# Attention loop of a two-layer model: second maximum scores ahead of the first weighted sum on TensorE, output normalised two batches at a time

**Trace summary.** The page is one execution under the profiler, slowest core; times in us unless marked ns, Lnnn a source line. Parts: engine busy times, 40 slices in busy tenths (PEclk is TensorE's granted clock), DMA queues, the critical chain, the costliest instruction groups (busy, mean ns, idle before and its releaser), DMA issues.

```text
span 330.9 us, 8183 instructions
## 1 busy us (share of the span) xinstructions
PE 281.8 (85%) x2892; PEld 155.0 (47%) x2892; DVE 253.5 (77%) x657; ACT 183.4 (55%) x291; POOL 182.9 (55%) x364
## 2 busy tenths in 40 slices
PE   2879999899988687878787878799668999999994
PEld 1444444454444345454545454556435454454441
DVE  5479999898899948887878787888875667666542
ACT  3355677687767456767676767667444233333330
POOL 7241876996994848484848585753254432223300
PEclk9999999999999859999999999999996999999998
DMA  7940000330330004343344434340000000111112
GB/s 241 312 88 1 3 1 3 103 95 2 100 100 2 4 4 114 96 126 85 95 116 111 103 90 120 81 129 9 4 8 2 0 10 22 34 33 32 32 32 63
DMA packets 26216, 21.55 MB, mean 65 GB/s; under 512 B 4385, under 2 KB 25537, under 8 KB 25921
## 3 DMA queue, kind: packets, MB, share of 16 engines
q1 hardware_dynamic: 25600, 20.11, 22.9%
q10 hardware_dynamic: 576, 0.94, 0.9%
HBM read 4.26 MB, written 2.10 MB: 19 GB/s over the span
## 4 chain that ended last, share of the span: by engine, by line
PE 44%; DVE 26%; POOL 12%; issue 12%; ACT 5%; POOLq 0%; DVEq 0%
PE psum L274 37%; DVE mx L886 11%; DVE hid L832 3%; POOL q_rest L1009 2%; POOL q_part L1011 2%; PE psum L432 2%; ACT q_f L678 1%; ACT v_pad L673 1%; POOL xn_tile L1070 1%; PE psum L458 1%; DVE projT L905 1%; PE psum L621 1%; POOL m_rest L1035 1%; PE psum L533 1%; PE psum L466 1%
## 5 line engine op out<-in xcount | busy, mean ns | idle before, releaser
L886 DVE TENSOR_REDUCE mx<-psum 128x8 f32<-128x1024 f32 x64 | 76.1, 1191 | 21.7 <-PE psum L274 21.7
L717 ACT ACTIVATE probs<-psum 128x1024 f32<-128x1024 f32 x64 | 65.3, 1023 | 30.2 <-PE psum L274 29.9
L274 PE MATMUL psum<-w_early,h0T 128*128 128x512 f32 x128 | 69.4, 627 | 0.0
L750 ACT ACTIVATE g_act<-psum,w_late 128x512 f32<-128x512 f32 x32 | 22.0, 687 | 45.5 <-PE psum L274 45.5
L274 PE MATMUL psum<-probs,v_pad 128*32 128x128 f32 x1024 | 42.9, 288 | 1.6 <-DVE o_turn L893 1.2
L274 PE MATMUL psum<-q_st,k_st 64*128 64x128 bf16 x512 | 26.2, 224 | 10.3 <-DVE mx L886 9.9
L274 PEld LDWEIGHTS psum<-probs,v_pad 128*32 128x32 f32 x1024 | 25.6, 112 | 18.5 <-issue 10.8
L274 PE MATMUL psum<-h2T,w_late 128*128 128x512 f32 x64 | 31.3, 605 | 0.0
L274 PE MATMUL psum<-g_act,w_late 128*128 128x512 f32 x64 | 28.8, 592 | 0.0
L700 ACT ACTIVATE hrnd<-hid,qscale 128x512 f32<-128x512 f32 x32 | 23.0, 720 | 8.6 <-DVE qscale L858 8.0
L694 ACT ACTIVATE gate<-psum,rstd 128x512 f32<-128x512 f32 x32 | 22.0, 687 | 9.6 <-PE psum L274 9.0
(11 more groups left out here) (125 smaller groups left out, 548.3 us busy)
## 6 DMA issues: line engine op xcount, KB each, us to landing
q_st<-q_part SPq DMA_DIRECT2D x48, 128.0 KB
k_st<-k_part SPq DMA_DIRECT2D x48, 128.0 KB, 2.4
x_tok<-x SPq DMA_DIRECT2D x8, 256.0 KB, 8.8
out<-out_t SPq DMA_DIRECT2D x8, 256.0 KB, 2.3
w_late<-late SPq DMA_DIRECT2D x1, 1159.5 KB, 9.6
w_early<-early ACTq DMA_DIRECT2D x3, 256.0 KB, 6.1
k_st<-k_st SPq DMA_DIRECT2D x4, 128.0 KB, 5.1
q_st<-q_st SPq DMA_DIRECT2D x4, 128.0 KB
```

The source lines that it names most:

```text
L274: return nc.tensor.matmul(o, w, m, start=start, stop=stop, skip_group_check=shares)
L717: nc.scalar.activation(probs[:, n % 3, :, :, :].rearrange("p f j q -> p (f j q)"), psum[:, pair[0]:pair[1] + 1, :].rearrange("p a b -> p ( ...
L750: nc.scalar.activation(g_act[:, f, :], bank(2 + f % 2), ACT.Gelu_apprx_tanh, bias=wl("b_f1")[:, f:f + 1]).then_inc(c_gelu[f], 1)
L886: v.tensor_reduce(mx[:, c % 2, :, r, :], psum[:, pair[0]:pair[1] + 1, :].rearrange("p f (j k) -> p f j k", j=4), X_AXIS, ALU.max, negate=T ...
```

**Old kernel.**

| quantity | value |
|---|---|
| median of 3 runs | 336.07 us (336.05 to 336.29) |
| span of the profiled execution | 330.9 us |
| TensorE matmul busy | 281.8 us (85%) |
| VectorE busy | 253.5 us (77%) |
| ScalarE busy | 183.4 us (55%) |
| GpSimd busy | 182.9 us (55%) |
| VectorE maximum reduces (L886), 64 | 76.1 us busy, 21.7 us idle before them |
| exponentials (L717), 64 | 65.3 us busy, 30.2 us idle before them |

**Reference program.**

```python
h = _layernorm(x) * g1[:, None, :] + b1[:, None, :]
qkv = h @ W_qkv.T + b_qkv
q, k, v = jnp.split(qkv, 3, axis=-1)
# each (B, P, NH, DH) -> (B, NH, P, DH), B = 32, P = 128, NH = 16, DH = 8
scores = jnp.einsum('bhqd,bhkd->bhqk', q, k) / math.sqrt(DH)
attn = jax.nn.softmax(scores, axis=-1)
o = jnp.einsum('bhqk,bhkd->bhqd', attn, v)
o = o.transpose(0, 2, 1, 3).reshape(B, P, H)
o = o @ W_o.T + b_o
x = res1 + o * a1[:, None, :]
# then a second layernorm and an MLP (128 -> 512 -> 128) with a residual
```

**Modification.** On TensorE, the maximum scores of the second half of batch b+3 are issued ahead of the weighted sum of the first half of batch b and ahead of the transpose of the maxima. The weighted sums of an even and an odd batch now lie side by side in bank 0 (columns 0, 128, 256 and 384), and the turn, the reciprocal, the multiplication and the turn back each handle two batches: the turn in even steps, ahead of the first maxima; the reciprocal in odd steps; the multiplication in odd steps; the turn back in odd steps, behind the second maxima. The three tiles double in size.

```diff
--- before.py
+++ after.py
@@ -223,9 +223,9 @@
         m_part = sb("m_part", [P, 2, 2, 4, SLOTS], BF16)
         m_T = sb("m_T", [HROWS, 2, P], BF16)
         probs = sb("probs", [P, 3, 2, 4, P])
-        o_turn = sb("o_turn", [P, NH // 2, 32])
-        rinv = sb("rinv", [P, NH // 2, 2])
-        o_norm = sb("o_norm", [P, NH // 2, 2, DH])
+        o_turn = sb("o_turn", [P, NH, 32])
+        rinv = sb("rinv", [P, NH, 2])
+        o_norm = sb("o_norm", [P, NH, 2, DH])
 
         projT = sb("projT", [D, GRP, P])
         xc = sb("xc", [P, GRP, D])
@@ -404,14 +404,18 @@
                 g, s = b // GRP, b % GRP
                 pe.wait_ge(b_exp, 2 * b + r + 1)
                 if r == 0:
-                    pe.wait_ge(b_turn, b) if b else pe.wait_ge(a_h0T, B)
+                    if b == 0:
+                        pe.wait_ge(a_h0T, B)
+                    elif b % 2 == 0:
+                        pe.wait_ge(b_turn, b // 2)
                     if s == 0:
                         pe.wait_ge(shared_set, SHARED["v", g] + 1)
+                at = (2 * r + b % 2) * P
                 for f in range(2):
                     i = f + 2 * r
                     for j in range(4):
                         rows = slice(VW * j, VW * (j + 1))
-                        last = mm(bank(AV_BANK)[rows, r * P:(r + 1) * P], v_pad[:, g % 2, s, j, WINDOW[i]:WINDOW[i] + VW],
+                        last = mm(bank(AV_BANK)[rows, at:at + P], v_pad[:, g % 2, s, j, WINDOW[i]:WINDOW[i] + VW],
                                   probs[:, (2 * b + r) % 3, f, j, :], i == 0, f == 1, True)
                 last.then_inc(b_av, 1)
 
@@ -445,7 +449,7 @@
                 last.then_inc(shared_mm, 1)
 
             def output_projection(g, n):
-                pe.wait_ge(b_norm, GRP * (g + 1))
+                pe.wait_ge(b_norm, GRP // 2 * (g + 1))
                 if g:
                     pe.wait_ge(c_proj, g)
                 mm(bank(n), wl("wo"), tile_cols(feat, GRP * g, GRP)).then_inc(c_proj_mm, 1)
@@ -489,12 +493,12 @@
                     project(*late_proj(b))
                 if b in FRONT:
                     front(*FRONT[b])
+                if pre:
+                    max_scores(b + LEAD, 1)
                 if on:
                     weigh(b, 0)
                 if 0 <= b + LEAD - 1 < B:
                     transpose_max(b + LEAD - 1)
-                if pre:
-                    max_scores(b + LEAD, 1)
                 if b in FRONT_END:
                     front(*FRONT_END[b])
 
@@ -886,18 +890,20 @@
                 v.tensor_reduce(mx[:, c % 2, :, r, :], psum[:, pair[0]:pair[1] + 1, :].rearrange("p f (j k) -> p f j k", j=4),
                                 X_AXIS, ALU.max, negate=True).then_inc(b_max, 1)
 
-            def normalize(b):
-                dve.wait_ge(b_av, 2 * b + 2)
-                if b:
-                    dve.wait_ge(b_prod, b)
+            def turn_pair(k):
+                dve.wait_ge(b_av, 4 * k + 4)
+                if k:
+                    dve.wait_ge(b_prod, k)
                 v.transpose(o_turn[:, :, :].rearrange("p (t s) c -> p t s c", s=2),
-                            bank(AV_BANK)[:, 0:2 * P].rearrange("p (s t c) -> p t s c", s=2, c=32)).then_inc(b_turn, 1)
-                dve.wait_ge(b_turn, b + 1)
+                            bank(AV_BANK).rearrange("p (s t c) -> p t s c", s=2, c=32)).then_inc(b_turn, 1)
+
+            def invert_sums(k):
+                dve.wait_ge(b_turn, k + 1)
                 v.reciprocal(rinv[:, :, :], o_turn[:, :, 16:18]).then_inc(b_rinv, 1)
 
-            def turn_back(b):
-                dve.wait_ge(b_prod, b + 1)
-                v.transpose(tile_cols(feat, b), o_norm[:, :, :, :].rearrange("p g e d -> p (g e d)")).then_inc(b_norm, 1)
+            def turn_back(k):
+                dve.wait_ge(b_prod, k + 1)
+                v.transpose(tile_cols(feat, 2 * k, 2), o_norm[:, :, :, :].rearrange("p g e d -> p (g e d)")).then_inc(b_norm, 1)
 
             def gate_projection(g):
                 dve.wait_ge(c_proj_mm, g + 1)
@@ -934,12 +940,12 @@
                 last.then_inc(c_h2T, 1)
 
             def attention(b):
-                if 0 <= b - 1 < B:
-                    normalize(b - 1)
+                if b >= 2 and b % 2 == 0:
+                    turn_pair(b // 2 - 1)
+                if b >= 3 and b % 2 or b == B:
+                    invert_sums((b - 2) // 2)
                 if 0 <= b + LEAD < B:
                     maxima(b + LEAD, 0)
-                if 0 <= b - 1 < B:
-                    turn_back(b - 1)
                 g = (b + 8) // GRP
                 if b >= 0 and b % GRP == 0 and g < NG:
                     cast_q(g)
@@ -951,6 +957,8 @@
                     add_residual(0, MISC_BANK)
                 if 0 <= b + LEAD < B:
                     maxima(b + LEAD, 1)
+                if b >= 3 and b % 2 or b == B:
+                    turn_back((b - 2) // 2)
                 if b == 28:
                     statistics(0)
                 if b == 29:
@@ -1086,12 +1094,12 @@
                 if s in (17, 25):
                     k_rest_second((s - 17) // 8)
 
-            def scale_output(b):
-                pool.wait_ge(b_rinv, b + 1)
-                if b:
-                    pool.wait_ge(b_norm, b)
+            def scale_output(k):
+                pool.wait_ge(b_rinv, k + 1)
+                if k:
+                    pool.wait_ge(b_norm, k)
                 p.tensor_tensor(o_norm[:, :, :, :], o_turn[:, :, 0:16].rearrange("p g (e d) -> p g e d", e=2),
-                                rinv[:, :, :].unsqueeze(3).to_broadcast([P, NH // 2, 2, DH]), ALU.mult).then_inc(b_prod, 1)
+                                rinv[:, :, :].unsqueeze(3).to_broadcast([P, NH, 2, DH]), ALU.mult).then_inc(b_prod, 1)
 
             def layer_norm(g):
                 xs = tile_cols(x_tok, GRP * g, GRP).rearrange("p (s d) -> p s d", s=GRP)
@@ -1109,8 +1117,8 @@
             def attention(b):
                 if 0 <= b + LEAD - 1 < B:
                     split_max(b + LEAD - 1)
-                if 0 <= b - 1 < B:
-                    scale_output(b - 1)
+                if b >= 3 and b % 2 or b == B:
+                    scale_output((b - 2) // 2)
                 if b == 29:
                     layer_norm(0)
                 if b == 31:
```

**Estimate beforehand.** TensorE's 13.7 us of busy time per four batches was the floor; 0.9 us of stalls made 14.6 against 16.6, so 2.0 us on six groups, 12 us, rounded down to 11: 325 us, range 319 to 332 us.

**Outcome.** Change in run time: -4.7%.

The changed kernel takes 321.0 us (median of 4 runs, 318.75 to 323.8) against 336.06 us before; the ratio is 0.9527, 95% interval 0.9466 to 0.9589. The forecast was 325 us. Ratios and intervals in this document leave out slow runs, here the one of 323.8 us, over 1.5% above the fastest, and so differ a little from the quotients of the medians.

A forecast was written before the change was run, and what follows sets the result against it.

The forecast's parts named there:

- The circle between TensorE and VectorE: Attention loop: VectorE waits 15.5 us in 100 for TensorE's last maximum scores, TensorE 9.1 for the maximum; early scores open it.
- The gain from pairing: VectorE's normalisation: half as many, longer instructions, 3.96 down to 2.8 us per four batches, busy time to about 12.8 us.
- The floor: Attention loop: TensorE's untouched busy time, 13.7 us per four batches, becomes the limit, 2.9 us under 16.6.
- 0.9 us of stalls: Per four batches above TensorE's floor: VectorE's even-step wait for the previous weighted sum, and the key cast between two reduces.
- The sum: Whole kernel: 2.0 us on each of six groups, 12 us, rounded down by one to 11 us; 325 us.
- the ends of the loop: First and last steps of the attention loop: claimed to add little to the 12 us gain.
- late start of the last pair: End of the loop: the reason for rounding the 12 us gain down by one, to 11 us.
- The way to a slower kernel: TensorE held at early maximum scores by a late exp, 0.1 us in 32 steps, about 339 us; chance of slower 0.04.

**Why the forecast held, and which of its steps failed.**

**Main cause.** The gain of 15 us needs two edits together, and the merging of two batches' normalisation into pairs is neither. One is the order on TensorE, the second maximum scores ahead of the weighted sum and the transpose. The other is the new place of the turn back on VectorE, behind the second maximum reduce and not ahead of the casts (a turn back is the transpose that puts the normalised output into `feat`; the casts make bf16 parts of later queries and keys). With both, and the output normalised a batch at a time as before, the kernel took 319.16 us (ratio to before 0.9478). With the order alone it took 334.98 us (0.9989), with pairs and the late turn back but the old order 332.17 us (0.9912), and with the whole change except for the place of the turn back 335.62 us (0.9960). The whole change is at 0.9527.

**The circle between TensorE and VectorE: right.** The forecast said that the last maximum scores wait for the weighted sum and for ScalarE to empty the shared bank, and that VectorE and then TensorE wait for them in turn. TensorE's wait for a maximum fell from 9.1 us in 100 to 0.2 us in 87, and the steps with a query or key projection went from 4.2 to 3.6 us, with the order alone as with the whole change. But the circle held only part of the 9.1 us: 5.9 were five waits of 1.18 us in the one step in four with the value projection, where the key cast makes the maximum late. With the scores ahead of the transpose only, and the rest of the change kept, the kernel took 323.98 us, against 332.17 with the old order: of the two things that held them up, the transpose and its wait mattered most.

**The gain from pairing: wrong.** The forecast counted the merging as work taken from VectorE, 3.96 down to 2.8 us per four batches. That size was nearly right: a turn, a reciprocal and a turn back measure 694, 340 and 433 ns, twice per four batches, so 2.9 us; the reciprocal was put at 270 ns by the rate of the transposes, 0.14 us per 128 columns, and grew by 87 ns for 16. VectorE's busy time came to 11.7 and 12.6 us in two stretches of four batches, against 12.8 in the forecast (12.7 by its own terms): the key cast is shorter too. But the loop doesn't need the merging, since it is as fast with one-batch normalisation (319.16 us) as with pairs (321.0 us). The forecast passed over what the same part of the diff does to the order on VectorE. Ahead of the casts, the turn back waits for GpSimd's multiplication (0.07 us in the kernel before, 0.67 with the new order alone, up to 1.0 with pairs), and the key cast behind it runs beside a GpSimd subtraction: 1.00 to 1.13 us in place of 0.41 to 0.45. The second reduce is late by both, and TensorE waits 1.2 to 1.7 us. The Trainium skill, page "SBUF — State Buffer", section "Who interferes with whom", says that a VectorE cast in a mode with two ports and a GpSimd instruction need the same pair of ports, and that the later one stands still until the other has ended. By that rule the traces agree: with the order alone the subtraction ended at 182.14 us and the cast, begun at 181.29, at 182.42, 0.28 us later.

**The order alone was worth nothing, which the forecast didn't see.** It took the opening of the circle for the gain and the pairs for a help. With the order alone, the three steps other than the value step (the one with the value projection) save 1.1 us per four batches, and the value step gives it back, 6.55 us in place of 5.12. The wait there grew from 1.18 to 1.42 us. In four of five value steps the granted clock went from 1.00 to 0.50 late in that wait; the fifth had the same wait, kept 1.00, and took 5.22 us, and its four batches 15.78 in place of 16.8. So it is the lower clock that took the gain back, and the late reduce that kept the value step from gaining. With the change and an early turn back the clock fell behind three of five waits of about 1.6 us, and the two value steps without a fall took 5.4 us where the change has 3.83. The kernel before kept 1.00 in its profiled execution. The Trainium skill, page "TensorE: Matmul & The Clock Gate", section "What's actually happening", says that a gate passes half or all of the clock's pulses by how busy the engine has been of late; with the order alone eight exp-score matmuls took 0.61 us at 0.50 and 0.40 at 1.00, which agrees.

**The floor: right in size, incomplete in kind.** The forecast took TensorE's 13.7 us of busy time per four batches as the floor, 0.9 us of stalls above it, and so 14.6 us. It measured 13.56 busy in 14.27, so the stalls were 0.7 us. Of the two that were named, VectorE's wait for the weighted sum came to 1.6 us in 12 turns, and the key cast between two reduces takes 0.45 us since its move and not 1.13; what is left is mostly TensorE's wait for GpSimd's split of the maxima, 3.4 us in 87. But TensorE isn't the only floor. With three quarters of the columns left out of the later projections its busy time fell by 10.8 us, and the time not measurably (319.46 us). The transposes then waited 8.7 us for GpSimd's split and 4.6 us for ScalarE's copies.

**The sum: 4 us too high, in the ends of the loop.** The forecast counted 2.0 us on each of six groups of four batches, 12 us, little for the ends of the loop, and one off for a late start of the last pair. By the first exp scores, the traces have 12.3 us over these six groups. That the 12 was met is in part luck: the groups that hold all three projections save 2.5 us, but one of them lost 0.9 again to a wait for the DMA that carries the maxima, and the last two, with fewer projections, save 2.0 and 1.0. The mis-sized term is the ends, with the one taken off: the first four batches (19.1 to 17.8 us) and the last steps (15.05 to 13.76) give 1.3 us each, 2.6 in place of minus one. The spans of the two profiles differ by 14.5 us.

**The way to a slower kernel: not seen.** It said that TensorE would be held at the early scores by a late exponential. In the changed kernel TensorE's weight loads wait for the exponentials 1.2 us in 87.

**Left open.** How much of the late reduce is the turn back's wait for GpSimd and how much the slow cast wasn't separated; both went with the one move. One step shows the cast without that wait: with order and late turn back and no pairs, one cast of five still took 1.03 us, TensorE waited 0.68 us, and the step took 4.48 us in place of 3.77. The runs of the changed kernel (318.75 to 323.8 us) go with their mean granted clock, 0.973 and 0.975 in the two shorter ones, 0.966 and 0.959 in the others; why it differs isn't known. Its exp scores waited twice for the DMA that carries the maxima, 0.81 and 0.56 us, which no run tested.

**What to carry to other kernels.**

On an engine that works in order, an instruction that waits for another engine should stand behind the work that a third engine is waiting for; its place can be worth more than its size. When a diff moves an instruction while it merges others, test the place alone, as one moved call was worth 15 to 16 us here and the merging nothing that could be measured. And when a circle is opened on one engine, look for the next longest wait in the same loop, since here a wait of 1.4 us and the lower clock that came with it took back all that the opening gave.

**What the runs showed of the hardware.**

A cast of 128x512 from f32 to bf16 on VectorE took 0.41 to 0.45 us when GpSimd ran only short instructions beside it. It took 1.13 us when begun 0.31 us behind the start of a GpSimd tensor_tensor of 1.16 us, and 1.00 us when begun 0.45 us behind; in both cases it ended 0.28 us after that instruction. The maximum reduces that read PSUM took 1.2 us beside the same GpSimd work.

TensorE's granted clock fell to its lower level, 1.2 GHz, inside a loop that was otherwise busy, 0.3 to 0.6 us before the end of four of five waits of 1.42 us (order alone; a wait of 0.7 us had ended 1.5 us before each of the five), and 0.5 to 1.7 us behind three of five waits of about 1.6 us (early turn back). With the order alone it stayed there for up to 6.8 us, and a value step took 6.55 to 7.07 us where it took 5.22 with the same wait at the full clock. None of the five waits of 1.18 us at the same place in the profiled execution of the kernel before was followed by a fall.
